# An embedding tower on one core: GpSimd's table gathers moved in between its own products, eight of the first forty held for TensorE

## The chip, the cores and the metric

One core of a Trainium2 chip runs the kernel. The metric is device time in microseconds (us) of one execution, lower is better; a run is compared by the median of its executions. Engines are named as in the profile: PE is TensorE (PEld its weight loads), DVE is VectorE, ACT is ScalarE, POOL is GpSimd, SP is SyncE; ACTq and SPq are the DMA queues of ACT and SP.

## The reference

For 512 samples, 32 embedding rows of 16 floats are looked up, one from each of 32 tables; three layers multiply pairs of rows elementwise and mix them by weights; the sums over the 16 columns go through a small dense network to one number per sample.

```python
e = jnp.stack([tbl_0[ids[:, 0]], ..., tbl_31[ids[:, 31]]], axis=1)
x0 = e
xk = x0
for W in (W0, W1, W2):
    xk = relu(einsum('bmd,bhd,mhk->bkd', x0, xk, W))
    outs.append(sum(xk, axis=2))
h = concatenate([concatenate(outs, axis=1), dense_ctx], axis=1)
h = maximum(h @ W_top1 + b_top1, 0)
h = maximum(h @ W_top2 + b_top2, 0)
y = h @ W_top3
```

## The kernel before

The 512 samples are cut into eight pairs of halves: `p` from 0 to 7 names the pair, `t` the half of 32 samples. Layer `n` (0, 1 or 2) of pair `p` is a stage, and STAGES (line 38) sets one order for all engines: (0,0), (1,0), (0,1), (1,1), (0,2), (2,0), (1,2), (0,3), (2,1), and so on, so that after the first stages each pair brings a round of three stages (1,p), (0,p+1), (2,p-1).

**Gathers.** A half needs 256 table rows per partition group; POOL fetches them by eight indirect DMAs, each of 128 rows (line 288), from an index list that it adds up once (line 311). There are 16 halves, so 128 gathers. Four buffers (GATHERED) hold gathered halves, so the gathers of half 4 and later wait until SP has stored the half four places before (`x0_stored`). SP stores a gathered half to DRAM twice (line 223) and loads it back in three layouts: `h_form` (line 233) and the two sets of rotated rows `r0_forms` and `r1_forms` (lines 247 and 254, 1 MB each). SP does this in the fixed order of `p`.

**Products.** A layer is a sum over pairs of rows: an elementwise product z of a left factor with rotated rows, then matmuls of z with weights that add up in PSUM. DVE makes most products (line 493, four chunks of 512 columns for each `t`, one unit `z_vector`), POOL a part of them (line 304, two chunks for each `t`; the two `t` together are one unit `z_pool`). The layer (1,p) has two POOL units, that is four POOL products, the layer (2,p) has one unit for `p` below 5 and two or three later; there are 58 POOL products. POOL's factor `xj1_forms` is the result of the layer before, which ACT writes as `x_sb` (line 361) and sends by DMA (line 373).

**TensorE's order.** PE adds up a layer in a fixed order (`layer`, line 608): the first two DVE units, then all POOL units (`pool_part`, line 558), then the remaining DVE units. It raises `z_vector_used` after each DVE unit. Behind layer (1,p) come the unit of (0,p+1), the squares (line 569, which raise `z_square_used`), and behind the second DVE unit of a layer a `select` (line 577), which copies the next left factor into PSUM and raises `selected`. ACT's `x_sb` of layer 0 waits for `z_square_used`.

**POOL's order.** POOL issues the gathers of five halves (HALVES_FIRST, forty gathers) in one run. Then for every stage of layer 1 or 2 it makes all products of the stage and issues the eight gathers of one half behind them:

```python
            for half in range(HALVES_FIRST):
                gather(half)
            half = HALVES_FIRST
            for n, p in STAGES:
                if n > 0:
                    products(n, p)
                    if half < 2 * NP:
                        gather(half)
                        half += 1
```

Of the kernel before, what the change touches and what calls it, by code (L numbers as in the profile page):

```python
# [16 lines left out]
NP = B // (2 * TB)  # L17
G = M // 4
# [16 lines left out]
GATHERED = 4  # L35
# [9 lines left out]
STAGES.append((2, NP - 1))  # L45
LAYERS = [_stage for _stage in STAGES if _stage[0] > 0]

HALVES_FIRST = 5


def pool_chunks(n, p):
# [6 lines left out]
def form_buffer(n, p):  # L58

    return 0 if n == 1 or p == NP - 1 else 1  # L60


def form_loads(n, p):

    return NP + 1 if (n, p) == (2, NP - 1) else p + 1
# [12 lines left out]
def pool_units(n, p):  # L78
    if n == 0:
        return []  # L80
    chunks = pool_chunks(n, p)
    first = 4 - min(4, chunks)
    units = [(1, s, s + 2) for s in range(first, 4, 2)]
    return units + [(0, s, s + 2) for s in range(4 - max(0, chunks - 4), 4, 2)]


VECTOR_BEFORE, POOL_BEFORE, STAGE_AT, LAYER_AT = {}, {}, {}, {}
# [10 lines left out]
def pool_after_q(stage, q):  # L98

    last = [k for k, unit in enumerate(pool_units(*stage)) if unit[0] == q]  # L100
    return POOL_BEFORE[stage] + last[-1] + 1 if last else None


def vector_after(stage):
# [8 lines left out]
def build(nc, table, ids, base, w0, w0_mirror, not_twice, w12, select, dense, w_top1, b_top1, w_top2, b_top2, w_top3,  # L113
# [3 lines left out]
    with ExitStack() as ctx:  # L117
# [3 lines left out]
        def sem(name):  # L121
            return ctx.enter_context(nc.semaphore(name))
# [58 lines left out]
        x0_stored = [[sem(f"x0_stored_p{p}_t{t}") for t in range(2)] for p in range(NP)]  # L181
# [4 lines left out]
        selected = sem("selected")  # L186
        left_copied = sem("left_copied")
        z_vector_ready = sem("z_vector_ready")
        z_vector_used = sem("z_vector_used")
# [27 lines left out]
        def _(sp):  # L217
# [23 lines left out]
            def load_r0(p, t):  # L241
                if p >= R0_SLOTS:
                    sp.wait_ge(z_vector_ready, 2 * vector_after((2, p - R0_SLOTS)))
                    for n in (1, 2):
                        if pool_after_q((n, p - R0_SLOTS), 0):
                            sp.wait_ge(z_pool_ready, 2 * pool_after_q((n, p - R0_SLOTS), 0))
                sp.dma_start(r0_forms[:, p % R0_SLOTS, t].rearrange("p s c -> p (s c)"), rotated(p, t, 0)
                             ).then_inc(r0_loaded[p % R0_SLOTS][t], 16)
# [29 lines left out]

        @block.gpsimd
        def _(pool):  # L280
            def gather(half):
                p, t = divmod(half, 2)
                if half >= GATHERED:
                    before = divmod(half - GATHERED, 2)
                    pool.wait_ge(x0_stored[before[0]][before[1]], 32)
                for g in range(G):
                    at = half * G + g
                    nc.gpsimd.indirect_dma_start(  # L288
                        gathered_rows[:, half % GATHERED, g], None, table,
                        bass.IndirectOffsetOnAxis(ap=row_index[:, at:at + 1], axis=0)  # L290
                    ).then_inc(rows_gathered[p][t], 16)

            def products(n, p):
                for k, (q, s0, s1) in enumerate(pool_units(n, p)):
                    forms = (r0_forms[:, p % R0_SLOTS], r1_forms[:, p % R1_SLOTS])[q]
                    unit = POOL_BEFORE[n, p] + k
                    for t in range(2):
                        if k == 0:
                            pool.wait_ge(r1_loaded[p % R1_SLOTS][t], 16 * (p // R1_SLOTS + 1))
                            pool.wait_ge(r0_loaded[p % R0_SLOTS][t], 16 * (p // R0_SLOTS + 1))  # L300
                            pool.wait_ge(xj1_loaded[form_buffer(n, p)][t], 16 * form_loads(n, p))
                        if unit >= NZP and t == 0:
                            pool.wait_ge(z_pool_used, unit - NZP + 1)
                        nc.gpsimd.tensor_tensor(  # L304
                            z_pool[:, unit % NZP, t], forms[:, t, s0:s1],
                            xj1_forms[form_buffer(n, p)][:, t].unsqueeze(1).broadcast_to([128, s1 - s0, C]),
                            ALU.mult
                        ).then_inc(z_pool_ready, 1)

            pool.wait_ge(ids_loaded, 32)  # L310
            nc.gpsimd.tensor_tensor(row_index[:].rearrange("p (k g) -> p k g", g=G), ids_all[:],
                                    table_base[:].unsqueeze(1).broadcast_to([128, NP * 2, G]), ALU.add
                                    ).then_inc(index_ready, 1)
            pool.wait_ge(index_ready, 1)
            for half in range(HALVES_FIRST):
                gather(half)
            half = HALVES_FIRST
            for n, p in STAGES:
                if n > 0:
                    products(n, p)  # L320
                    if half < 2 * NP:
                        gather(half)
                        half += 1

        @block.scalar
        def _(act):
# [383 lines left out]
```

## Time and profile before

| | us |
|---|---|
| median of 3 runs | 376.39 |
| lowest and highest | 375.4 and 381.85 |
| the profiled execution, own time | 375.65 |
| span of the profiled execution, first to last instruction | 373.8 |
| PE busy (share of the span) | 301.6 (81%) |
| DVE busy | 270.1 (72%) |
| POOL busy | 258.3 (69%) |
| ACT busy | 60.0 (16%) |

Busy time counts what an engine executes, not its waits; PE's granted clock is 1.00 at 2.4 GHz and 0.50 at 1.2 GHz. A shift inside the trace is worth the same in the execution's own time, which lies 1.85 us above the span.

### The profile page before, as it was taken

How to read it: one execution, taken by the hardware profiler on the slowest of the kernel's cores; microseconds unless marked ns; L12 is line 12 of the kernel's file. 1: busy time of each engine (PE TensorE's matmuls, PEld its weight loads, DVE VectorE, ACT ScalarE, POOL GpSimd, SP SyncE). 2: the span in 40 equal slices, each digit the busy share in tenths (PEclk: the TensorE clock that was granted, in tenths of full speed). 3: DMA queues.
4: the chain of work that ended last, by engine and by line, in shares of the span. 5: the costliest groups of instructions: out<-in, count | busy, mean ns of one | idle time of the engine just before them, and what ended most of it. 6: DMA issues, size and time to landing. Idle time of an engine off the chain costs nothing.

```text
span 373.8 us, 3518 instructions
## 1 busy us (share of the span) xinstructions
PE 301.6 (81%) x1320; PEld 99.5 (27%) x1320; DVE 270.1 (72%) x152; ACT 60.0 (16%) x111; POOL 258.3 (69%) x191
## 2 busy tenths in 40 slices
PE   0000702993999999899999999999999999998996
PEld 0000200330333332232332333233323333332434
DVE  0020204954999979999999999999999799847301
ACT  1011000211120031003101220122032013113012
POOL 5777750972978988797889889887909579809000
PEclk9999985798899999999999999999999999999999
DMA  7457689005934287449339824873491201200000
GB/s 226 59 153 244 160 222 362 7 7 125 382 132 76 32 274 283 75 118 380 102 62 268 317 27 93 311 242 64 122 394 65 56 10 52 56 0 2 0 0 0
DMA packets 50773, 51.99 MB, mean 139 GB/s; under 512 B 37474, under 2 KB 40036, under 8 KB 46532
## 3 DMA queue, kind: packets, MB, share of 16 engines
q1 hardware_dynamic: 40340, 39.92, 32.7%
q10 hardware_dynamic: 6320, 10.79, 10.8%
q0 software_dynamic: 4096, 1.06, 3.1%
q8 instruction: 10, 0.16, 0.2%
q14 instruction: 7, 0.06, 0.0%
HBM read 41.26 MB, written 2.10 MB: 116 GB/s over the span
## 4 chain that ended last, share of the span: by engine, by line
DVE 30%; PE 29%; issue 9%; DMA 3%; ACT 1%; ACTq 1%; DVEq 0%; SPq 0%
DVE z_vector L493 29%; PE result L543 22%; DMA r_forms<-x_rows 3%; DVE d_sums L472 1%; PE left L577 1%; PE result L592 1%; PE y_psum L592 1%; PE y_psum L598 1%; PE result L598 1%; ACTq L373 1%; PE left L656 1%; PE left L645 1%; ACT left L346 0%; PE y_psum L604 0%; DVEq L492 0%
## 5 line engine op out<-in xcount | busy, mean ns | idle before, releaser
L493 DVE TENSOR_TENSOR z_vector<-left,r_forms 128x2048 f32<-128x2048 f32 (+1 forms) x122 | 255.7, 2156 | 73.5 <-PE left L577 40.1
L543 PE MATMUL result<-z_vector,w_sb 128*64 128x512 f32 x920 | 210.5, 609 | 55.0 <-issue 42.5
L304 POOL TENSOR_TENSOR z_pool<-r_forms,xj_forms 128x1024 f32<-128x1024 f32 x58 | 135.9, 2378 | 46.9 <-DMA xj_forms<-x_sb 28.8
L288 POOL DMA_INDIRECT gathered_rows<-table,row_index x128 | 121.7, 951 | 37.4 <-issue 36.5
L543 PEld LDWEIGHTS result<-z_vector,w_sb 128*64 128x64 f32 x920 | 66.9, 140 | 193.4 <-issue 178.7
L543 PE MATMUL result<-z_pool,w_sb 128*64 128x512 f32 x232 | 53.3, 599 | 0.0
L361 ACT ACTIVATE x_sb<-result 128x512 f32<-128x512 f32 x24 | 14.4, 599 | 182.9 <-PE result L543 144.9
L472 DVE TENSOR_REDUCE d_sums<-x_sb 128x32 f32<-128x512 f32 x24 | 16.0, 673 | 19.7 <-ACT x_sb L361 19.7
L577 PE MATMUL left<-x_sb,select_sb 64*128 64x512 f32 x64 | 19.0, 671 | 13.6 <-ACT x_sb L361 13.6
L543 PEld LDWEIGHTS result<-z_pool,w_sb 128*64 128x64 f32 x232 | 15.4, 136 | 35.4 <-issue 34.3
L346 ACT ACTIVATE left<-xj_forms 128x512 f32<-128x512 f32 x32 | 18.1, 595 | 20.5 <-DMA xj_forms<-x_sb 12.6
L337 ACT ACTIVATE left<-h_form 128x512 f32<-128x512 f32 x16 | 9.6, 602 | 63.0 <-DVE z_vector L493 28.3
L577 PEld LDWEIGHTS left<-x_sb,select_sb 64*128 64x128 f32 x64 | 5.0, 192 | 26.7 <-issue 24.2
L340 ACT ACTIVATE z_square<-h_form 128x512 f32<-128x512 f32 x16 | 9.8, 613 | 0.0
L543 PE MATMUL result<-z_square,w_sb 128*64 128x512 f32 x32 | 8.2, 592 | 0.0
L499 DVE TENSOR_TENSOR w_sb<-w_sb,w_extra 128x192 f32<-128x192 f32 x1 | 0.4, 359 | 4.5 <-DMA fold_mask<-not_twice 4.5
L377 ACT ACTIVATE r_forms<-d_sums 64x192 f32<-64x192 f32 (+1 forms) x11 | 3.4, 312 | 1.1 <-DVE d_sums L472 0.8
L543 PEld LDWEIGHTS result<-z_square,w_sb 128*64 128x64 f32 x32 | 2.3, 137 | 4.6 <-issue 4.6
L645 PE MATMUL left<-r_forms,w_top_sb 128*128 128x128 f32 (+1 forms) x16 | 2.1, 280 | 1.7 <-ACT r_forms L377 1.7
L592 PE MATMUL y_psum<-r_forms,w_top_sb 128*128 128x384 f32 (+1 forms) x8 | 3.1, 512 | 0.0
L592 PE MATMUL result<-r_forms,w_top_sb 128*128 128x384 f32 (+1 forms) x8 | 3.1, 512 | 0.0
L598 PE MATMUL y_psum<-r_forms,w_top_sb 128*128 128x384 f32 x8 | 2.8, 499 | 0.0
(32 smaller groups left out, 26.0 us busy)
## 6 DMA issues: line engine op xcount, KB each, us to landing
r_forms<-x_rows SPq DMA_DIRECT2D x32, 1024.0 KB, 8.0
xj_forms<-x_sb ACTq DMA_DIRECT2D x32, 256.0 KB
h_form<-x_rows SPq DMA_DIRECT2D x16, 256.0 KB
gathered_rows<-table,row_index POOLq DMA_INDIRECT x128
x_rows<-gathered_rows SPq DMA_DIRECT2D x32, 64.0 KB, 2.5
w_sb<-w ACTq DMA_DIRECT2D x1, 1024.0 KB, 5.1
w_top_sb<-w_top ACTq DMA_DIRECT2D x1, 512.0 KB
w_top_sb<-w_top ACTq DMA_DIRECT2D x1, 256.0 KB
```

The lines of the kernel that those rows point to most:

```text
L288: nc.gpsimd.indirect_dma_start(gathered_rows[:, half % GATHERED, g], None, table, bass.IndirectOffsetOnAxis(ap=row_index[:, at:at + 1], ax ...
L304: nc.gpsimd.tensor_tensor(z_pool[:, unit % NZP, t], forms[:, t, s0:s1], xj1_forms[form_buffer(n, p)][:, t].unsqueeze(1).broadcast_to([128, ...
L337: nc.scalar.activation(left[:, t, 1], h_form[:, t], ACT.Copy).then_inc(left_copied, 1)
L340: nc.scalar.activation(z_square[:, t], h_form[:, t], ACT.Square).then_inc(z_square_ready, 1)
L346: nc.scalar.activation(left[:, t, 1], xj1_forms[form_buffer(n, p)][:, t], ACT.Copy).then_inc(left_copied, 1)
L361: nc.scalar.activation(x_sb[n][:], result[n][:], ACT.Relu).then_inc(x_ready[n], 1)
L472: nc.vector.tensor_reduce(d_sums[:, n, p * TB:p * TB + TB], x_sb[n][:].rearrange("p (b d) -> p b d", d=D), AXIS.X, ALU.add).then_inc(x_sum ...
L493: nc.vector.tensor_tensor(z_vector[:, unit % NV, t, 0:s1 - s0], left[:, t, bank].unsqueeze(1).broadcast_to([128, s1 - s0, C]), forms[:, t, ...
L543: done = nc.tensor.matmul(result[n][K * t:K * t + K], weights, z[:, t], start=first, stop=last)
L577: done = nc.tensor.matmul(left[:, t, 0], select_sb[K * t:K * t + K], x_sb[n - 1][K * t:K * t + K], start=True, stop=True)
L592: done = nc.tensor.matmul(bank[:, 0:EARLY * 2 * TB], w_top1_sb[0:rows, half, 128 * k:128 * k + 128], top_in[0:rows, half, :, 0:EARLY * TB] ...
L598: done = nc.tensor.matmul(bank[:, 0:EARLY * 2 * TB], w_top2_sb[:, n, 128 * (k - N1):128 * (k - N1) + 128], hidden1[:, n], start=n == 0, st ...
```

## The change

HALVES_FIRST goes; GATHERS_FIRST = 40 and a small function say which gathers stand behind which product. Only POOL's list changes; the lists of the other four engines are the same, instruction for instruction.

```diff
-HALVES_FIRST = 5
+GATHERS_FIRST = 40
+def gathers_behind(products):
+
+    return GATHERS_FIRST + 8 * (products - 1) // 3, GATHERS_FIRST + 8 * products // 3
...
-            def gather(half):
-                p, t = divmod(half, 2)
-                if half >= GATHERED:
-                    before = divmod(half - GATHERED, 2)
-                    pool.wait_ge(x0_stored[before[0]][before[1]], 32)
-                for g in range(G):
+            rows = [(half, g) for half in range(2 * NP) for g in range(G)]
+
+            def gather(first, end):
+                for half, g in rows[first:end]:
+                    p, t = divmod(half, 2)
+                    if half >= GATHERED and g == 0:
+                        before = divmod(half - GATHERED, 2)
+                        pool.wait_ge(x0_stored[before[0]][before[1]], 32)
                     at = half * G + g
                     nc.gpsimd.indirect_dma_start(
...
                             ALU.mult
                         ).then_inc(z_pool_ready, 1)
+                        behind = gathers_behind(POOL_BEFORE[n, p] * 2 + 2 * k + t + 1)
+                        gather(behind[0], behind[1])
...
             pool.wait_ge(index_ready, 1)
-            for half in range(HALVES_FIRST):
-                gather(half)
-            half = HALVES_FIRST
+            gather(0, 32)
+
+            pool.wait_ge(selected, 1)
+            for k in range(2):
+                gather(32 + 4 * k, 36 + 4 * k)
+                pool.wait_ge(z_vector_used, k + 2)
             for n, p in STAGES:
-                if n > 0:
-                    products(n, p)
-                    if half < 2 * NP:
-                        gather(half)
-                        half += 1
+                products(n, p)
```

So 32 gathers run freely; gathers 33 to 36 wait for the first `selected`, gathers 37 to 40 for the second `z_vector_used` (the first DVE unit of layer (1,0) multiplied), and the first product for the third (its second unit). Behind each of the first 33 products then stand two, three and three gathers in turn; product 33, the first of layer (2,4), is the last that has gathers behind it.

POOL's list at its start, before. The first `z_pool` rows are the four products of layer (1,0); "x7" counts further rows of the kind.

```order
L288 DMA gathered_rows<-table,row_index 128x16 x31
L288 DMA gathered_rows<-table,row_index 128x16 [waits x0_stored_p0_t0]
L288 DMA gathered_rows<-table,row_index 128x16 x7
L304 TENSOR_TENSOR z_pool<-r_forms,xj_forms 128x1024 [waits xj1_loaded0_t0,r0_loaded_0_t0,r1_loaded_0_t0]
L304 TENSOR_TENSOR z_pool<-r_forms,xj_forms 128x1024 [waits xj1_loaded0_t1,r0_loaded_0_t1,r1_loaded_0_t1]
L304 TENSOR_TENSOR z_pool<-r_forms,xj_forms 128x1024 x2
L288 DMA gathered_rows<-table,row_index 128x16 [waits x0_stored_p0_t1]
```

The same place in the change, with the two unit boundaries of layer (1,0): the second and the fourth product end a unit.

```order
L295 DMA gathered_rows<-table,row_index 128x16 [waits x0_stored_p0_t0,selected]
L295 DMA gathered_rows<-table,row_index 128x16 x3
L295 DMA gathered_rows<-table,row_index 128x16 [waits z_vector_used]
L295 DMA gathered_rows<-table,row_index 128x16 x3
L311 TENSOR_TENSOR z_pool<-r_forms,xj_forms 128x1024 [waits r0_loaded_0_t0,xj1_loaded0_t0,r1_loaded_0_t0,z_vector_used]
L295 DMA gathered_rows<-table,row_index 128x16 [waits x0_stored_p0_t1]
L295 DMA gathered_rows<-table,row_index 128x16
L311 TENSOR_TENSOR z_pool<-r_forms,xj_forms 128x1024 [waits xj1_loaded0_t1,r0_loaded_0_t1,r1_loaded_0_t1]
L295 DMA gathered_rows<-table,row_index 128x16 x3
L311 TENSOR_TENSOR z_pool<-r_forms,xj_forms 128x1024
```

Eight gathers that stood ahead of all waits for `xj1_loaded` now stand behind three signals of PE, and eight more of half 5, which stood behind the fourth product, stand between the first and the fourth.

POOL's list at layer (1,1), before: four products in a row, gathers of half 6 behind them.

```order
L304 TENSOR_TENSOR z_pool<-r_forms,xj_forms 128x1024 [waits xj1_loaded0_t0,r0_loaded_1_t0,r1_loaded_1_t0]
L304 TENSOR_TENSOR z_pool<-r_forms,xj_forms 128x1024 [waits xj1_loaded0_t1,r0_loaded_1_t1,r1_loaded_1_t1]
L304 TENSOR_TENSOR z_pool<-r_forms,xj_forms 128x1024 [waits z_pool_used]
L304 TENSOR_TENSOR z_pool<-r_forms,xj_forms 128x1024
L288 DMA gathered_rows<-table,row_index 128x16 [waits x0_stored_p1_t0]
```

And in the change, where the first two gathers of half 6 stand ahead of the first of these products.

```order
L295 DMA gathered_rows<-table,row_index 128x16 [waits x0_stored_p1_t0]
L295 DMA gathered_rows<-table,row_index 128x16
L311 TENSOR_TENSOR z_pool<-r_forms,xj_forms 128x1024 [waits xj1_loaded0_t0,r0_loaded_1_t0,r1_loaded_1_t0]
L295 DMA gathered_rows<-table,row_index 128x16 x3
L311 TENSOR_TENSOR z_pool<-r_forms,xj_forms 128x1024 [waits xj1_loaded0_t1,r0_loaded_1_t1,r1_loaded_1_t1]
L295 DMA gathered_rows<-table,row_index 128x16 x3
L311 TENSOR_TENSOR z_pool<-r_forms,xj_forms 128x1024 [waits z_pool_used]
L295 DMA gathered_rows<-table,row_index 128x16 [waits x0_stored_p1_t1]
L295 DMA gathered_rows<-table,row_index 128x16
L311 TENSOR_TENSOR z_pool<-r_forms,xj_forms 128x1024
```

Eight gathers now lie between the first and the fourth product of the layer: three, three and two.

## Rows read from the trace of the kernel before

**Rows 1.** The page: busy shares, and PE and its clock in 40 slices.

```profile
PE 301.6 (81%) x1320; PEld 99.5 (27%) x1320; DVE 270.1 (72%) x152; ACT 60.0 (16%) x111; POOL 258.3 (69%) x191
...
PE   0000702993999999899999999999999999998996
...
PEclk9999985798899999999999999999999999999999
```

**Rows 2.** Timeline of PE: start, duration, operation, count, idle time before and its releaser.

```profile
40.18 6.40 PE L543 MATMUL result<-z_vector,w_sb 128*64 128x512 f32 x16 [40.18 <-issue]
46.40 1.04 PE L543 MATMUL result<-z_square,w_sb 128*64 128x512 f32 x4
59.38 2.08 PE L577 MATMUL left<-x_sb,select_sb 64*128 64x512 f32 x4 [11.94 <-ACT x_sb L361]
66.13 8.81 PE L543 MATMUL result<-z_vector,w_sb 128*64 128x512 f32 x32 [4.67 <-DVE z_vector L493]
74.76 3.62 PE L543 MATMUL result<-z_pool,w_sb 128*64 128x512 f32 x16
...
93.51 8.78 PE L543 MATMUL result<-z_vector,w_sb 128*64 128x512 f32 x32 [4.59 <-DVE z_vector L493]
...
103.28 3.65 PE L543 MATMUL result<-z_pool,w_sb 128*64 128x512 f32 x16
```

**Rows 3.** Timeline of ACT around the first `x_sb`.

```profile
33.69 0.61 ACT L340 ACTIVATE z_square<-h_form 128x512 f32<-128x512 f32 x1
58.64 0.60 ACT L361 ACTIVATE x_sb<-result 128x512 f32<-128x512 f32 x1 [24.34 <-remote]
```

**Rows 4.** Timeline of POOL, 52 to 127 us.

```profile
52.53 0.95 POOL L288 DMA_INDIRECT gathered_rows<-table,row_index  x1 [0.30 <-issue]
66.31 9.36 POOL L304 TENSOR_TENSOR z_pool<-r_forms,xj_forms 128x1024 f32<-128x1024 f32 x4 [12.84 <-DMA xj_forms<-x_sb]
75.81 0.99 POOL L288 DMA_INDIRECT gathered_rows<-table,row_index  x1
...
92.36 9.32 POOL L304 TENSOR_TENSOR z_pool<-r_forms,xj_forms 128x1024 f32<-128x1024 f32 x4 [6.81 <-DMA xj_forms<-x_sb]
...
110.61 0.95 POOL L288 DMA_INDIRECT gathered_rows<-table,row_index  x1 [0.30 <-issue]
111.57 4.72 POOL L304 TENSOR_TENSOR z_pool<-r_forms,xj_forms 128x1024 f32<-128x1024 f32 x2
116.45 1.00 POOL L288 DMA_INDIRECT gathered_rows<-table,row_index  x1 [0.16 <-issue]
117.75 0.95 POOL L288 DMA_INDIRECT gathered_rows<-table,row_index  x1 [0.30 <-issue]
```

**Rows 5.** Windows: stretch, length, busy us (count) of PE, PEld, DVE, ACT, POOL; PEclk, DMA share, GB/s.

```profile
47.50:58.60 11.10, 0.00 (x0) 0.00 (x0) 0.00 (x0) 0.00 (x0) 4.73 (x5) 0.73 0.85 275
...
92.00:96.00 4.00, 2.49 (x6) 0.77 (x8) 4.00 (x3) 1.20 (x2) 3.64 (x2) 0.50 1.03 337
...
205.60:240.40 34.80, 34.39 (x157) 10.96 (x157) 34.80 (x20) 6.22 (x11) 29.88 (x24) 1.00 0.57 172
```

**Rows 6.** By line: duration ns min/median/max, first and last start us.

```profile
L304 POOL TENSOR_TENSOR z_pool<-r_forms,xj_forms x58: 2351/2380/2397, 66.3 to 342.8; 128x1024 f32<-128x1024 f32 x58
...
L288 POOL DMA_INDIRECT gathered_rows<-table,row_index x128: 943/947/1112, 3.6 to 260.9; - x128
```

**Rows 7.** Timeline of PE, the first unit of (1,0), and the waits of 144 to 171 us.

```profile
66.13 5.38 PE L543 MATMUL result<-z_vector,w_sb 128*64 128x512 f32 x16 [4.67 <-DVE z_vector L493]
...
145.36 3.65 PE L543 MATMUL result<-z_vector,w_sb 128*64 128x512 f32 x16 [0.82 <-issue]
...
150.35 3.65 PE L543 MATMUL result<-z_vector,w_sb 128*64 128x512 f32 x16 [0.48 <-DVE z_vector L493]
...
154.74 3.65 PE L543 MATMUL result<-z_vector,w_sb 128*64 128x512 f32 x16 [0.74 <-issue]
...
170.78 3.65 PE L543 MATMUL result<-z_vector,w_sb 128*64 128x512 f32 x16 [0.74 <-issue]
```

## Prediction

> **What bounds the kernel now.** I read the page first, then the timeline of TensorE, then those of ScalarE and GpSimd at TensorE's gaps, and last the windows. The page says that TensorE is the engine to watch: 81% of the span, idle almost only in the first quarter, and from about 100 us on at nine tenths at full clock [rows 1]. In a later round of three stages the windows show it at 34.39 us of 34.80, while GpSimd has 29.88 us of work of which the 0.30 us between gathers is not counted [rows 5]. So a delay of GpSimd in the first 130 us is not made up by TensorE later, and what the change saves there is saved for good.
>
> TensorE's gaps in that quarter are these [rows 2]. It has nothing until 40.18. It ends the squares of pair 0 at 46.40 + 1.04 = 47.44, yet the first `x_sb` on ScalarE, which needs only that signal, starts at 58.64, with "remote" as what it waited for [rows 3]: a hole of 11.2 us. Then `select` runs to 61.46, VectorE makes the first products, and TensorE adds up two units of layer (1,0) from 66.13 to 74.94. GpSimd's products had begun at 66.31 [rows 4], so TensorE goes straight on to them at 74.76. In the hole GpSimd issues the last of the first forty gathers, the last one at 52.53, and TensorE's clock falls, to a mean of 0.73 [rows 4, 5].
>
> **The change part by part.** The sum is made against the profiled execution's own 375.65 us, 0.74 below the median of 376.39. What the measurement can tell from no change is 2%, 7.5 us. All places are those of the trace of before; where the whole program shifts, only differences count.
>
> First, the hole. The last of the forty ends at 52.53 + 0.95 = 53.5 [rows 4], and eight steps of 1.25 back from there gathers 33 to 40 began at 43.5, ahead of the end of the squares; now none is issued between the 32nd and the first `selected`. The hole stands nowhere else in the trace, and it ends 5 us after the last of those eight was issued. The trace does not show what holds the signal, so the two ends are a gain of 0 and of 11.2. I take 11.2, since transfers of rows and stores alone, as they go on later, hold no other signal of TensorE so long: -11.2.
>
> Second, the start of the products. Gathers 33 to 36 are issued behind `selected`, from 61.5 to 66.2 (three steps of 0.95 + 0.30 and one 0.95). Gathers 37 to 40 wait for the first unit, which ends at 66.13 + 5.38 = 71.5 [rows 7], and last until 76.2; the third signal, at 74.94, has come by then. So the first product starts at 76.2 and not at 66.31. It lasts 2.38 [rows 6]. Behind a product come 0.15 of idle time, a first gather that takes 1.30 to the next, a last one of 0.95, and the next product follows at once (110.61 + 0.95 = 111.56, product at 111.57) [rows 4]: a group of two gathers is 0.15 + 1.30 + 0.95 = 2.40, of three 3.65. The products then end at 78.6, 83.4 (78.6 + 2.40 + 2.38), 89.4 and 95.4.
>
> TensorE needs the second of these for the first POOL unit and the fourth for the second. It stands from 74.9 to 83.4, 8.5 us, where it did not stand before. Such idle times cost the clock too: a burst that starts at 93.51 after 4.59 us of waiting is granted 0.50, 1.2 GHz, in 92 to 96 [rows 2, 5]. At 1.2 GHz a unit of two chunks takes 3.4 and not 1.7, so it ends at 86.8 and TensorE stands again until 95.4, 8.6 us. A burst from the cold costs 1.9 us more than a warm one: the unit from 66.13 took 5.38, the next one 8.81 - 5.37 = 3.44 [rows 2, 7]. So the second POOL unit, 1.7 us of work, and what follows are late by that much, and the part of layer (1,0) that ended at 74.76 + 3.62 = 78.4 ends at 95.4 + 1.7 + 1.9 = 99.0: +20.6.
>
> Third, layer (1,1). Its products are released by a load of `xj1_forms` that hangs on TensorE's squares, so they start at 92.36 + 20.6 = 113.0 and last 4 x 2.38 + 3.65 + 3.65 + 2.40 = 19.2, to 132.2, where before all four took 9.32 [rows 4]. TensorE ends the first POOL unit of this layer half-way through its 3.65 us from 103.28 [rows 2], 105.2 + 20.6 = 125.8; it waits 6.4 for the fourth product and pays the cold start of 1.9 once more: +8.3.
>
> Fourth, the rounds after that. One round on GpSimd holds six products and sixteen gathers: 6 x 2.38 + 2 x 2.40 + 4 x 3.65 = 33.7 us, against a round of 34.8 on TensorE [rows 5]. It just fits; the products of a round are ahead of their use again from layer (1,2) on. I take 0, and name the cover: 1.1 us a round. If each of the twelve switches between gather and product cost 0.1 more than the rows show, the cover is gone. The gathers themselves end earlier in the order than before, so the stores and loads of later pairs are not late: half 5, which is issued last in 75.81 + 9.75 = 85.6 at present, is issued by 89.4 + 3.65 = 93.0, 7.5 later, while what reads it, layer (0,2), comes over 20 later.
>
> Fifth, VectorE. While TensorE stands, VectorE fills its three buffers, and is ahead of it afterwards. The four waits of TensorE at 145 to 171 us, 0.82 + 0.48 + 0.74 + 0.74 = 2.8 [rows 7], hang on products that a late 1 MB load holds back, and go: -2.8.
>
> Sum: -11.2 + 20.6 + 8.3 + 0 - 2.8 = +14.9, so 375.65 + 14.9 = 390.6 us, 4% slower.
>
> One rule of the Trainium skill speaks against the first step. The row shows TensorE at 0.00 in the hole, with five gathers on GpSimd and the DMA engines at 0.85 [rows 5]. The page "SBUF — State Buffer", section "Who interferes with whom", says that DMA never contends with a compute engine and that PE and ACT never wait on anyone. By that rule the gathers can't be what holds TensorE's signal; the next case would hold. No row here settles it.
>
> **The rivals.** *The hole stays*, because something else than the eight gathers makes it (the stores of pair 1 and the 1 MB loads go on as before). For it: GpSimd issues gathers beside busy matmuls later too, at 102 to 126 us, and TensorE has no such hole there [rows 1, 4]. Against: only there do a run of forty gathers and the end of a stage meet. Then 375.65 + 14.9 + 11.2 = 401.8 us; a part of the hole gives something between.
>
> *GpSimd becomes the bound.* The hole goes, but switching between gathers and products costs more than the few such places of before show, say 0.3 us for each of twelve switches: 3.6 a round, 2.5 beyond the cover, over some four rounds 10: 400 us. For it: 33.7 of 34.8 is tight. Against: where a gather follows a product the rows show 0.14 (75.67 to 75.81) and 0.16 us [rows 4].
>
> *A gather behind a product is cheap*, and the change is not slower. If most of the 0.95 us is waiting for the gather before it, a gather behind 2.38 us of product might cost no more than the 0.30 of issue. Twenty gathers lie on the path (six up to the second product, six to the fourth, eight in layer (1,1)): 20 x 0.65 = 13 us less, 377.6. It decides from 0.58 us a gather on, where the sum falls within 2%. Against: of 128 gathers none took less than 943 ns, the first ones behind a pause included [rows 6]; for it, only that gathers have never stood singly.
>
> **How the numbers follow.** The forecast has 0.52; the hole that stays, in whole or in part, 0.32; GpSimd as the bound 0.10; the cheap gather 0.06. All but the last are slower by over 2% (above 383.9), and of the last I give 0.04 to no change and 0.02 to faster; of the forecast 0.03 may fall within 2% too. So faster 0.02, same 0.07, slower 0.91. The range starts at 384, where the sum has lost 6.6 us of its waits, and goes to 403, just above the hole that stays.
>
> **What would show it.** In the changed profile the first `x_sb` on ScalarE starts near 47.5 if the hole is gone, near 58.6 if not. TensorE stands twice for 8 to 9 us ahead of the two POOL units of layer (1,0) and once for 6 to 7 in (1,1), each released by `z_pool`, and its clock is 0.50 behind each. From layer (1,2) on it waits for `z_pool` by tenths at most. Wrong would be: gathers under 0.9 us behind a product; rounds over 35 us; or those three waits missing.

## The result and the profile after

The changed kernel takes 392.89 us (median of 10 runs, 390.35 to 395.55), the kernel before 376.23 on the same chip (10 runs, 375.40 to 384.39). The ratio is 1.0441, with a 95% interval of 1.0399 to 1.0483: slower by 4.4%, where 390.6 was forecast. Some runs of the kernel before are over 1.5% longer than its fastest; the ratios here and below leave them out, the medians don't. The profiled execution took 393.53 with a span of 391.7, so 17.9 us of span more than before.

The page shows TensorE busier in time and lower in share, and its clock lower in the sixth, eighth, ninth, eleventh and thirteenth of the 40 slices (and higher in the seventh, where the old hole ended), against [rows 1].

```profile
PE 308.4 (79%) x1320; PEld 100.3 (26%) x1320; DVE 270.3 (69%) x152; ACT 60.0 (15%) x111; POOL 260.2 (66%) x191
...
PE   0000646329493999999999999999999999998996
...
PEclk9999958568695999999999999999999999999999
```

TensorE was busy 6.8 us longer for the same 1320 instructions. The added idle time and the slow work behind it stand in the first third of the span, as the next view shows.

Timeline of TensorE after (start, duration, operation, count, idle time before and its releaser); against [rows 2, 7].

```profile
45.08 1.04 PE L551 MATMUL result<-z_square,w_sb 128*64 128x512 f32 x4
49.73 1.25 PE L585 MATMUL left<-x_sb,select_sb 64*128 64x512 f32 x4 [3.62 <-ACT x_sb L369]
55.66 9.65 PE L551 MATMUL result<-z_vector,w_sb 128*64 128x512 f32 x32 [4.67 <-DVE z_vector L501]
74.05 3.68 PE L551 MATMUL result<-z_pool,w_sb 128*64 128x512 f32 x8 [8.74 <-POOL z_pool L311]
86.07 3.68 PE L551 MATMUL result<-z_pool,w_sb 128*64 128x512 f32 x8 [8.35 <-POOL z_pool L311]
89.54 8.05 PE L551 MATMUL result<-z_vector,w_sb 128*64 128x512 f32 x32
...
104.87 8.94 PE L551 MATMUL result<-z_vector,w_sb 128*64 128x512 f32 x32 [4.59 <-DVE z_vector L501]
...
123.55 3.68 PE L551 MATMUL result<-z_pool,w_sb 128*64 128x512 f32 x8 [6.81 <-POOL z_pool L311]
```

The squares end at 45.08 + 1.04 = 46.12 and `select` starts at 49.73: the hole has shrunk. The first two DVE units end at 65.31; in the kernel before they ended at 74.94, 9.6 us later. Then TensorE stands for 8.74 and 8.35 us, each time for `z_pool`, and both units run at half clock: 3.68 us for eight matmuls, where all sixteen took 3.62 in [rows 2]. In layer (1,1) it stands for 6.81 more, with the same slow unit behind it. The granted clock is in the windows of the first and the third of these units (stretch, length, busy us of PE, PEld, DVE, ACT, POOL, clock, DMA share, GB/s); in 86 to 90 us it is 0.50 too.

```profile
74.00:78.00 4.00, 3.68 (x8) 0.76 (x8) 0.00 (x0) 0.00 (x0) 3.23 (x4) 0.51 0.04 4
123.00:127.00 4.00, 3.45 (x8) 0.99 (x10) 0.58 (x1) 0.00 (x0) 3.23 (x4) 0.50 0.04 4
```

ScalarE at the hole, against [rows 3], and GpSimd's list from the end of the free gathers, against [rows 4].

```profile
48.99 0.60 ACT L369 ACTIVATE x_sb<-result 128x512 f32<-128x512 f32 x1 [14.87 <-remote]
```

```profile
42.60 0.94 POOL L295 DMA_INDIRECT gathered_rows<-table,row_index  x1 [0.30 <-issue]
51.26 0.95 POOL L295 DMA_INDIRECT gathered_rows<-table,row_index  x1 [7.71 <-PE left L585]
...
62.15 0.95 POOL L295 DMA_INDIRECT gathered_rows<-table,row_index  x1 [6.19 <-PE result L551]
...
66.88 2.36 POOL L311 TENSOR_TENSOR z_pool<-r_forms,xj_forms 128x1024 f32<-128x1024 f32 x1
69.39 0.98 POOL L295 DMA_INDIRECT gathered_rows<-table,row_index  x1 [0.16 <-issue]
70.68 0.95 POOL L295 DMA_INDIRECT gathered_rows<-table,row_index  x1 [0.30 <-issue]
71.65 2.35 POOL L311 TENSOR_TENSOR z_pool<-r_forms,xj_forms 128x1024 f32<-128x1024 f32 x1
...
77.65 2.36 POOL L311 TENSOR_TENSOR z_pool<-r_forms,xj_forms 128x1024 f32<-128x1024 f32 x1
...
83.67 2.35 POOL L311 TENSOR_TENSOR z_pool<-r_forms,xj_forms 128x1024 f32<-128x1024 f32 x1
```

Here stands the cause of the waits. Gathers 33 to 36 wait for `select` and 37 to 40 for the first DVE unit, so the first product starts at 66.88, and the products end at 69.24, 74.00, 80.01 and 86.02, each held up by nothing but the gathers in front of it.

The rounds are no longer than they were. Three rows of the kernel before, and the same three instructions after:

```profile
137.46 3.65 PE L543 MATMUL result<-z_pool,w_sb 128*64 128x512 f32 x16
...
175.43 3.65 PE L543 MATMUL result<-z_pool,w_sb 128*64 128x512 f32 x16
...
210.23 3.65 PE L543 MATMUL result<-z_pool,w_sb 128*64 128x512 f32 x16
```

```profile
158.76 3.65 PE L551 MATMUL result<-z_pool,w_sb 128*64 128x512 f32 x16
...
193.29 3.65 PE L551 MATMUL result<-z_pool,w_sb 128*64 128x512 f32 x16
...
228.10 3.65 PE L551 MATMUL result<-z_pool,w_sb 128*64 128x512 f32 x16
```

They are 21.30, 17.86 and 17.87 us later. So all of the loss is made ahead of 140 us, a part comes back between layers (1,2) and (1,3), and from then on nothing changes: 34.81 us a round after, 34.80 before. The window of such a round shows the engines as full as in [rows 5] (columns as above):

```profile
223.50:258.30 34.80, 34.39 (x158) 10.95 (x158) 34.80 (x20) 6.23 (x11) 28.52 (x23) 1.00 0.58 175
```

TensorE works 34.39 of 34.80 us at full clock, GpSimd 28.52.

### The profile page after: what moved, and what is told of

It is laid out like the page before. It is cut to its first block and busy times, and to the rows that moved or that the text cites. A ratio compares the mean times of both kernels' runs of the same rounds, so it can differ in the third digit from the quotient of the medians.

```text
span 391.7 us, 3520 instructions
## 1 busy us (share of the span) xinstructions
PE 308.4 (79%) x1320; PEld 100.3 (26%) x1320; DVE 270.3 (69%) x152; ACT 60.0 (15%) x111; POOL 260.2 (66%) x191
## 5 line engine op out<-in xcount | busy, mean ns | idle before, releaser
L295 POOL DMA_INDIRECT gathered_rows<-table,row_index x128 | 122.5, 957 | 47.4 <-issue 32.3
L551 PE MATMUL result<-z_pool,w_sb 128*64 128x512 f32 x232 | 59.2, 649 | 23.9 <-POOL z_pool L311 23.9
L480 DVE TENSOR_REDUCE d_sums<-x_sb 128x32 f32<-128x512 f32 x24 | 16.1, 676 | 19.7 <-ACT x_sb L369 19.7
L585 PE MATMUL left<-x_sb,select_sb 64*128 64x512 f32 x64 | 18.2, 644 | 4.3 <-ACT x_sb L369 4.3
```

The costliest lines, as they stand in the source:

```text
L295: nc.gpsimd.indirect_dma_start(gathered_rows[:, half % GATHERED, g], None, table, bass.IndirectOffsetOnAxis(ap=row_index[:, at:at + 1], ax ...
L480: nc.vector.tensor_reduce(d_sums[:, n, p * TB:p * TB + TB], x_sb[n][:].rearrange("p (b d) -> p b d", d=D), AXIS.X, ALU.add).then_inc(x_sum ...
L551: done = nc.tensor.matmul(result[n][K * t:K * t + K], weights, z[:, t], start=first, stop=last)
L585: done = nc.tensor.matmul(left[:, t, 0], select_sb[K * t:K * t + K], x_sb[n - 1][K * t:K * t + K], start=True, stop=True)
```

## The experiments

Two questions are tried: what makes the hole behind the squares (the gathers on GpSimd, or the 1 MB loads and stores), and which part of the change costs the time (the pacing of gathers 33 to 40, or the spreading behind single products). All times are medians; a ratio is to the kernel before on the same chip, with its 95% interval. Where an interval takes in 0.98 or 1.02, the kernel differs from the kernel before, but not surely by the 2% that the prediction took as its measure.

**The pacing without the spreading.** The change's first forty, then eight gathers behind each stage as before.

```diff
-                        behind = gathers_behind(POOL_BEFORE[n, p] * 2 + 2 * k + t + 1)
-                        gather(behind[0], behind[1])
...
                 gather(32 + 4 * k, 36 + 4 * k)
                 pool.wait_ge(z_vector_used, k + 2)
+            half = 5
             for n, p in STAGES:
-                products(n, p)
+                if n > 0:
+                    products(n, p)
+                    if half < 2 * NP:
+                        gather(8 * half, 8 * half + 8)
+                        half += 1
```

(against the changed kernel)

> The pacing alone: 32 gathers free, eight held for TensorE's three signals as in the change, but the later halves' gathers stand as before, eight behind each stage. My theory: the short hole of the change remains (a gain of some 9.7 us), the first product starts as late as in the change, and the four products of layer (1,0) then follow each other in 9.4 us, so TensorE waits some 6 us for the first POOL unit, 1 to 2 for the second, and pays one cold start of 1.9: +9.5, in sum 374 to 377 us. In layer (1,1) it waits for no product. Rival, that the delay comes from the three signals alone and not from the gathers between products: about 390 us, like the change.

Measured: 375.11 us, ratio 0.9965 (0.9928 to 1.0002). Timeline of TensorE:

```profile
43.38 1.04 PE L554 MATMUL result<-z_square,w_sb 128*64 128x512 f32 x4
48.56 2.08 PE L588 MATMUL left<-x_sb,select_sb 64*128 64x512 f32 x4 [4.13 <-ACT x_sb L372]
...
70.35 3.68 PE L554 MATMUL result<-z_pool,w_sb 128*64 128x512 f32 x8 [6.26 <-POOL z_pool L311]
74.94 3.68 PE L554 MATMUL result<-z_pool,w_sb 128*64 128x512 f32 x8 [0.91 <-POOL z_pool L311]
```

TensorE's hole is 4.1 us, two waits for `z_pool` take 7.2 us, and layer (1,1) has none. The pacing by itself loses by late products about what it gains at the hole.

**The spreading without the pacing.** Forty free gathers, then two or three behind each product.

```diff
-            gather(0, 32)
-            pool.wait_ge(selected, 1)
-            for k in range(2):
-                gather(32 + 4 * k, 36 + 4 * k)
-                pool.wait_ge(z_vector_used, k + 2)
+            gather(0, 40)
```

(against the changed kernel)

> The spreading alone: forty gathers run freely as before, and behind each product stand two or three as in the change. My theory: the hole of 11.2 us between the end of the squares and the first x_sb comes back, the first product starts at 66.3 as before, TensorE waits about 7 us for the second POOL unit of (1,0) and 6 to 7 for that of (1,1): 388 to 391 us. Rival, that spreading alone costs nothing because the pacing makes the lateness: 374 to 377 us. Rival, that spreading as such removes the hole: about 380 us.

Measured: 391.47 us, ratio 1.0356 (1.0289 to 1.0423).

```profile
44.04 1.04 PE L546 MATMUL result<-z_square,w_sb 128*64 128x512 f32 x4
60.84 2.08 PE L580 MATMUL left<-x_sb,select_sb 64*128 64x512 f32 x4 [15.77 <-ACT x_sb L364]
...
84.58 3.48 PE L546 MATMUL result<-z_pool,w_sb 128*64 128x512 f32 x8 [6.67 <-POOL z_pool L311]
```

The hole is back, from the end of the squares at 45.08 to 60.84, and even so, with products that begin early, TensorE waits 6.67 us for the second POOL unit, and 7.76 for that of layer (1,1). The spreading costs its waits whether the hole is there or not.

**The loads held, the gathers not.** The kernel before, with SP's 1 MB loads of pair 1, and all that SP issues behind them, held until the first `x_sb` is there.

```diff
+                if p == 1:
+                    sp.wait_ge(x_ready[0], 1)
```

> Before, with all its gathers in place, but SP holds the four 1 MB loads of pair 1 until the first x_sb is there, so that no such load runs between 47 and 58 us. My theory, that the gathers make the hole: it stays at about 11 us and the time at 375 to 379 us. Rival, that the hole needs the 1 MB loads beside the gathers: first x_sb near 49 and 365 to 368 us.

Measured: 378.74 us, ratio 1.0067 (1.0031 to 1.0103). TensorE, and SP's queue:

```profile
44.22 1.04 PE L545 MATMUL result<-z_square,w_sb 128*64 128x512 f32 x4
60.79 2.08 PE L579 MATMUL left<-x_sb,select_sb 64*128 64x512 f32 x4 [15.53 <-ACT x_sb L363]
```

```profile
60.67 1.16 SPq L247 DMA_DIRECT2D r_forms<-x_rows  x2
```

The 1 MB loads now start at 60.67, and the hole is still there, 45.26 to 60.79, longer than the 11.2 us to `x_sb` of [rows 3]. It doesn't need them. The window of its last 5 us says more (columns as above):

```profile
55.00:60.05 5.05, 0.00 (x0) 0.00 (x0) 0.00 (x0) 0.00 (x0) 0.00 (x0) 0.50 0.00 0
```

No engine works here and the DMA engines move nothing, neither loads nor stores nor the rows of the gathers, and still the signal comes to ScalarE only at 60.05, 14.8 us behind the squares. So what is late at the end of the hole doesn't wait for a transfer that this trace shows. The stores of pair 1 were held in no run, but SP issues them ahead of the hole in the kernels with a short hole too (from 38.5 us in the next one, from 38.4 here).

**Gathers 33 to 40 behind the squares, nothing else.** The kernel before with one wait.

```diff
             for half in range(HALVES_FIRST):
+                if half == 4:
+                    pool.wait_ge(z_square_used, 1)
                 gather(half)
```

> Before, with its runs of eight behind each stage, but the eight gathers of half 4 wait for the first z_square_used, the signal that stood in the hole; no other wait and no gather between products. My theory: a run of eight that starts after the signal holds the next signals by about 1 us only (as half 5 does in before), the first x_sb starts near 49 and the products a little after 58: 366 to 370 us, faster than both kernels. Rival, that any eight gathers beside TensorE's next signals (select, the first units of layer (1,0)) hold them as long again: 374 to 378 us.

Measured: 369.96 us, ratio 0.983 (0.9767 to 0.9893). TensorE, and GpSimd:

```profile
45.77 1.04 PE L545 MATMUL result<-z_square,w_sb 128*64 128x512 f32 x4
49.81 1.13 PE L579 MATMUL left<-x_sb,select_sb 64*128 64x512 f32 x4 [3.00 <-ACT x_sb L363]
...
64.83 1.94 PE L545 MATMUL result<-z_pool,w_sb 128*64 128x512 f32 x8 [0.54 <-POOL z_pool L304]
69.46 3.42 PE L545 MATMUL result<-z_pool,w_sb 128*64 128x512 f32 x8 [2.70 <-POOL z_pool L304]
```

```profile
49.30 0.95 POOL L288 DMA_INDIRECT gathered_rows<-table,row_index  x1 [5.80 <-remote]
...
59.03 2.37 POOL L304 TENSOR_TENSOR z_pool<-r_forms,xj_forms 128x1024 f32<-128x1024 f32 x1
```

The row at 49.30 is worth a second look: GpSimd itself waits for TensorE's squares, which ended at 46.81, and gets them at 49.30, as late as ScalarE does (`x_sb` at 49.07). So it isn't ScalarE that is late in taking the signal. The eight gathers then run as one group, the first product follows at 59.03, and TensorE waits 0.54 and 2.70 us for `z_pool`. This kernel is faster than the change and, by 1.1 to 2.3%, than the kernel before.

The same kernel once more, on the chip on which the eight behind the squares are also run with the spreading (below):

> The kernel in which gathers 33 to 40 alone wait for the squares of pair 0, once more. If the hole of 11 to 16 us is what was taken away: 369 to 372 us, ratio 0.98 to 0.99. Rival (its earlier advantage came from runs of the kernel before that were long on that chip): ratio 0.99 to 1.01.

Measured: 369.07 us, ratio 0.9807 (0.9769 to 0.9845). The gain holds.

**The same eight behind `select`.** As above with `pool.wait_ge(selected, 1)`.

> The same, but half 4's gathers wait for the first `selected`, as the change's first four do, and then run on without further waits; runs of eight behind each stage as before. My theory: first x_sb near 49, products from about 61, TensorE waits some 1 us for the first POOL unit and 3 for the second: 368 to 371 us. Rival, that the gathers beside the units of (1,0) hold its signals: 374 us or more.

Measured: 371.18 us, ratio 0.9872 (0.981 to 0.9934): the first product starts at 61.12 in place of 59.03, which costs 1.2 us. For most of the gain it is enough that the eight come behind the squares, as one run and not between products.

**The eight behind the squares, and the spreading.** The changed kernel with one wait for the squares in place of its three signals.

```diff
-            pool.wait_ge(selected, 1)
-            for k in range(2):
-                gather(32 + 4 * k, 36 + 4 * k)
-                pool.wait_ge(z_vector_used, k + 2)
+            pool.wait_ge(z_square_used, 1)
+            gather(32, 40)
```

> The change with gathers 33 to 40 waiting only for the end of the squares of pair 0, then its spreading. My theory (the hole and the spreading are two separate costs that add up): the first x_sb starts within 5 us of the end of the squares, the first product at 59, the second POOL unit of layer (1,0) can start at 59.0 + 4 x 2.37 + 2.40 + 2 x 3.65 = 78.2 where the kernel without spreading had 69.5, which is a wait of 8 to 11 us and a cold start; layer (1,1) loses 8 to 10 more, and 3 come back at the late loads: 14 to 19 over the 370.0 us of that kernel, 384 to 389. Rival (the spreading costs only because the pacing starts the products late): 372 to 376.

Measured: 384.12 us, ratio 1.0229 (1.0196 to 1.0262).

```profile
77.49 3.68 PE L549 MATMUL result<-z_pool,w_sb 128*64 128x512 f32 x8 [10.07 <-POOL z_pool L311]
...
113.95 3.68 PE L549 MATMUL result<-z_pool,w_sb 128*64 128x512 f32 x8 [5.47 <-POOL z_pool L311]
```

TensorE waits 10.07 us in layer (1,0) and 5.47 in (1,1), and each unit behind such a wait runs at half clock (3.68 us). On one chip the step from 369.07 to 384.12 is the spreading alone: 15.1 us.

**The spreading later.** The kernel before through half 7, then two or three gathers behind each product from layer (1,2) on.

```diff
-    return GATHERS_FIRST + 8 * (products - 1) // 3, GATHERS_FIRST + 8 * products // 3
+    if products <= 10:
+        return 0, 0
+    return 64 + 8 * (products - 11) // 3, 64 + 8 * (products - 10) // 3
...
-            gather(0, 32)
-
-            pool.wait_ge(selected, 1)
-            for k in range(2):
-                gather(32 + 4 * k, 36 + 4 * k)
-                pool.wait_ge(z_vector_used, k + 2)
+            gather(0, 40)
+            half = 5
             for n, p in STAGES:
                 products(n, p)
+                if n > 0 and half < 8:
+                    gather(8 * half, 8 * half + 8)
+                    half += 1
```

(against the changed kernel)

> Before up to the gathers of half 7 (forty free, then eight behind each stage), and the change's spreading, two, three and three behind a product, only from layer (1,2) on. The fourth term of the prediction says that a round with spread gathers fits into TensorE's round: then only one wait of 6.6 us for the second POOL unit of (1,2), a cold start of 1.9, and the 3 us of late loads given back: 379 to 382 us, with the hole as before. Rival, that spreading costs some us in every round: 390 us or more. Rival, that spreading costs only where GpSimd starts late: 374 to 377 us.

Measured: 385.51 us, ratio 1.0256 (1.0171 to 1.034), more than the 379 to 382 that were expected.

```profile
150.96 3.52 PE L552 MATMUL result<-z_pool,w_sb 128*64 128x512 f32 x8 [9.21 <-POOL z_pool L313]
```

One wait, 9.21 us, at the first layer that is spread, and none behind it. It is longer than expected, and the hole in this run was 16 us (from 44.41 to 60.50) where 11 had been reckoned with. The place of the first spread layer moves the wait, and doesn't take it away.

**A run of sixteen in another place.** 32 gathers at the start, and the eight of half 4 with those of half 5 behind the products of layer (1,0).

```diff
-HALVES_FIRST = 5
+HALVES_FIRST = 4
...
-                    if half < 2 * NP:
-                        gather(half)
-                        half += 1
+                    for _ in range(2 if half == 4 else 1):
+                        if half < 2 * NP:
+                            gather(half)
+                            half += 1
```

> Before, but with 32 gathers in the first run; the eight of half 4 stand behind the products of layer (1,0), followed by the eight of half 5. No wait is added and no gather stands between products. My theory, that the eight gathers across the end of the squares make the hole: first x_sb near 49, no wait of TensorE for POOL's products, 365 to 369 us. Rival, that something else makes the hole (the 1 MB loads, or the stores of pair 1) and the change escaped it otherwise: 375 to 378 us with the first x_sb near 58.6.

Measured: 373.61 us, ratio 0.9865 (0.9784 to 0.9947), more than expected. The last gather of GpSimd's run, which began at 68.47, and TensorE and VectorE beside it:

```profile
87.23 0.95 POOL L288 DMA_INDIRECT gathered_rows<-table,row_index  x1 [0.30 <-issue]
```

```profile
77.01 1.03 PE L544 MATMUL result<-z_square,w_sb 128*64 128x512 f32 x4
82.69 1.86 PE L578 MATMUL left<-x_sb,select_sb 64*128 64x512 f32 x4 [4.66 <-issue]
95.86 9.14 PE L544 MATMUL result<-z_vector,w_sb 128*64 128x512 f32 x32 [11.31 <-DVE z_vector L494]
```

```profile
91.31 8.88 DVE L494 TENSOR_TENSOR z_vector<-left,r_forms 128x2048 f32<-128x2048 f32 x4 [21.33 <-remote]
```

The first hole has shrunk (the first `x_sb` comes at 48.86, 4.5 us behind the squares), and another has come where the long run went. The squares of pair 1 end at 78.04, and their `x_sb` starts at 82.05; `select` ends at 84.55, and VectorE gets it at 91.31, 3.1 us behind the end of the last gather. So a long run of gathers delays signals of TensorE at 80 to 90 us too, and to VectorE as well as to ScalarE. That the expected time was missed lies in the main in this second hole; a wait of 1.89 us for `z_pool`, which was not expected either, is a smaller part.

**The run thinned out.** The kernel before, with a fill of an unused buffer on GpSimd behind each of gathers 33 to 40, so that they are 3.04 us apart and not 1.25.

```diff
+                    if half == 4:
+                        nc.gpsimd.memset(z_pool[:, 2].rearrange("p t s c -> p (t s c)"), 0.0).then_inc(paused, 1)
+                        pool.wait_ge(paused, g + 1)
```

> Before with all forty gathers ahead of the products, but a fill of an unused product buffer on GpSimd (about 2 us, leaving nothing behind that is read) after each of gathers 33 to 40, so that these eight stand as loosely as behind the change's products and go on until about 65 us. If a dense run is what holds TensorE's signal, the first x_sb starts near 49 although gathers go on around it. If any gather in flight holds it, it starts only some 5 us behind the last one, near 70. The time itself is late in both cases, since the products start some 10 us late: about 380 and about 400 us.

Measured: 377.32 us, ratio 1.0006 (0.9958 to 1.0054), less than both expected times. ScalarE, and GpSimd:

```profile
52.98 0.60 ACT L365 ACTIVATE x_sb<-result 128x512 f32<-128x512 f32 x1 [20.11 <-remote]
```

```profile
46.74 0.95 POOL L289 DMA_INDIRECT gathered_rows<-table,row_index  x1 [0.27 <-POOL z_pool L294]
...
64.98 0.95 POOL L289 DMA_INDIRECT gathered_rows<-table,row_index  x1 [0.27 <-POOL z_pool L294]
```

The squares ended at 45.20, and `x_sb` starts at 52.98, 12 us ahead of the last gather. So a gather in flight doesn't hold the signal up until the last one is done, as the rival had it. The hole of 7.8 us lies between the two that had been expected, nearer to the short one; it is longer than in the kernels that issue no gather there, so thin gathers may hold the signal too, for less.

## Why the prediction was right, step by step

The sum was +14.9 and the span grew by 17.9. Its terms against the rows:

| step | predicted | measured | from |
|---|---|---|---|
| the hole behind the squares | -11.2 | -9.6 | end of the first two units, 65.31 against 74.94 |
| late products, layer (1,0) | +20.6 | +21.0 | from there to the start of layer (1,1), 104.87 against 93.51: +11.4 in all |
| layer (1,1) | +8.3 | +8.9 | its POOL units end at 127.23 and not 106.93: +20.3 in all |
| later rounds | 0 | 0 | 34.81 us against 34.80 |
| waits at the late loads | -2.8 | -3.4 | shift of 21.30 in (1,2), 17.86 in (1,3) |

The measured terms add up to 16.9; the missing 1.0 lies between the shifts of 20.3 and 21.3, right behind the slow POOL unit of layer (1,1). There the clock costs more than the 1.9 us of the prediction: the next two DVE units take 8.08 us (127.02 to 135.10) where they took 7.04 before. In layer (1,0) it is the same, 8.05 at 89.54 against 7.05.

**First, the hole.** The step was right in its cause and a little too large. In the kernels that hold the eight gathers until the squares or longer (the change, and the experiments with the pacing, the squares, `select`, the run of sixteen, and the squares with spreading) the first `x_sb` comes 2.3 to 4.5 us behind the squares; in those that let them run beside the squares it comes 11.2 us behind (the kernel before) and 14.8 to 16.1 (forty free and spread, the held loads, the later spreading). In the later rounds of the change, with gathers in twos and threes, `x_sb` follows the squares within 0.04 to 0.06 us. That the hole isn't gone can be laid to the 32 gathers ahead of it, a dense run too, which ends at 43.5; no run here leaves that one out. In the change 2.9 us of hole are left (46.12 to 48.99), which the step took as gone, so 8.3 us were gained there. The other 1.3 of the 9.6 are luck: the squares ended that much sooner, and TensorE's first burst starts anywhere from 37.67 to 40.18 us in these profiles, ahead of anything that the edits touch. The rival that the hole stays, falls with the held loads and with the kernel of one wait. With it falls the prediction's use of the Trainium skill, page "SBUF — State Buffer", section "Who interferes with whom". That section is on SBUF's ports, and there this trace agrees: the squares took 1.04 us with gathers beside them (46.40, before) and 1.04 with none being issued (45.08, after). The prediction read it as a rule for signals too, and as such it doesn't hold: what TensorE had finished reached ScalarE, VectorE and GpSimd late.

**Second and third, the late products.** Moved by the 9.6 us of the first step, the first product starts at 76.5 (76.2 in the prediction), the four end at 78.9, 83.6, 89.6 and 95.7 (78.6, 83.4, 89.4, 95.4), TensorE stands for 8.74 and 8.35 (8.5 and 8.6) and for 6.81 in layer (1,1) (6.4). The price of a gather between two products was the term that carried this, and the row at 69.39 gives it: 0.98 us behind 0.16 of idle time, the next at 70.68, the next product at 71.65. That a gather behind a product is cheap is thereby out: of the 128 none took under 943 ns and the median is 947, as in [rows 6].

**Fourth, the rounds.** GpSimd did not become the bound: no wait for `z_pool` stands behind 127 us, and the rounds are as long as before, so the reckoned cover of 1.1 us a round was enough.

**What each part costs.** The medians make one chain: 376.3 before; 369.1 with the eight held for the squares; 384.1 with the spreading on top (these three on one chip); 392.9 with the pacing by `select` and two DVE units in place of the squares (on the chip of the result, where the kernel before takes 376.2). So the shorter hole is worth -7, the spreading +15 and the later signals +9. The last fits the 8.6 us by which the first product is late, 66.88 in the change against 58.28 with the squares' signal. Without the spreading the same signals cost 5.2 us (375.11 against 369.96, on two chips), with a first product 6.6 us later (65.64 against 59.03). The spreading costs so much because layers (1,0) and (1,1) use their products as soon as these are made: each gather ahead of the fourth product of a layer is on TensorE's path there. In the kernels that keep the eight behind the layer, TensorE waits for `z_pool` at most 6.26 us, where the products begin late, and 2.70 where they don't.

## What to carry to other kernels

Work that is needed late goes behind a group of results that is needed now, not between them: on an engine that runs in order, each piece in between is on the path of the last result when that is used at once, even where a round has room for all of it. Where a consumer starts long after its producer ended, see what else is sending completions in that stretch, and move that by one wait on the late signal itself; a later signal costs up to as much as it is later. A gain from one part and a loss from another are told apart by building each part alone, which here gave a kernel 1.7 and 1.9% faster than before.

## What was not expected of the hardware

A dense run of indirect DMAs on GpSimd, one per 1.25 us, delays the signals by which TensorE releases other engines, which in the later rounds of the change take 0.04 to 0.06 us from the squares' end to `x_sb`. Behind a run of 40 that ended at 53.5 the first `x_sb` started at 58.6 to 60.5, though the squares had ended at 44.4 to 47.4; behind a run of 32 that ended at 43.5 it started at 47.8 to 49.1, with the squares at 43.8 to 46.8. In both the start follows the end of the run by some 4 to 7 us, and the end of the squares hardly matters. Beside a run of 16 the delay was 4.0 and 6.8 us, and a run thinned to one per 3.04 us gave 7.8.

Runs of eight delay too, though little. Two rows of the kernel before show it behind the eight gathers that end at 85.56:

```profile
85.06 1.04 PE L543 MATMUL result<-z_square,w_sb 128*64 128x512 f32 x4
87.14 0.60 ACT L361 ACTIVATE x_sb<-result 128x512 f32<-128x512 f32 x1 [4.69 <-PE result L543]
```

The squares end at 86.10 and `x_sb` comes 1.04 us later; with the held loads and with the later spreading the same takes 1.8 us at the end of such a run (88.36 to 90.14, and 116.93 to 118.74). At 114.66 us of the kernel before the squares end 3.1 us behind a run of eight, and `x_sb` follows in 0.04. So what the prediction set down for the rival, that gathers beside the matmuls of 102 to 126 us left no hole, compared runs of eight with a run of forty.

What inside the chip holds the signal isn't settled. No run shows the path that it takes, and it wasn't tried to give the gathers fewer completions. The window from 55 to 60.05 us of the held loads says only that it isn't data on the move.

The kernel before scattered from 374.5 to 382.8 us on the last chip, the one with the eight held for the squares from 366.3 to 369.9 beside it. The hole was 11.2 us in one profile of such a run of 40 and 14.8 to 16.1 in three others, so its length may be what varies; this is an inference from single profiles, and isn't shown.
